# Graph attention stream: one query for two heads, two tiles scored side by side, and a new order on VectorE and ScalarE

**Profiler page.** The page is one execution under the profiler, slowest core; times in us unless marked ns, Lnnn a source line. Parts: engine busy times, 40 slices in busy tenths (PEclk is TensorE's granted clock), DMA queues, the critical chain, the costliest instruction groups (busy, mean ns, idle before and its releaser), DMA issues. The chain is left out here.

```text
span 2666.2 us, 37522 instructions
## 1 busy us (share of the span) xinstructions
PE 2564.8 (96%) x13403; PEld 1311.1 (49%) x13403; DVE 2096.7 (79%) x3205; ACT 1703.1 (64%) x3108; POOL 1412.1 (53%) x382
## 2 busy tenths in 40 slices
PE   7999999999999999999999999999899999999885
PEld 4454555555555545554554545455434445444454
DVE  7988889889889888988989889888373556457357
ACT  5777777777777777777777777777201134344476
POOL 6776777777667677776767767666420100000100
PEclk9999999999999999999999999999899999999898
DMA  4000000000000000000000000000100000000000
GB/s 111 9 13 13 9 9 9 13 9 9 13 9 9 13 9 9 9 13 13 9 13 9 13 13 9 13 9 1 28 1 1 0 1 1 5 5 5 5 5 13
DMA packets 106636, 30.48 MB, mean 11 GB/s; under 512 B 96150, under 2 KB 97238, under 8 KB 106454
## 3 DMA queue, kind: packets, MB, share of 16 engines
q1 hardware_dynamic: 106454, 28.08, 5.4%
HBM read 25.70 MB, written 2.36 MB: 11 GB/s over the span
## 5 line engine op out<-in xcount | busy, mean ns | idle before, releaser
L663 POOL TENSOR_SCALAR st_floor_l<-st_tiles 128x1024 bf16<-128x1024 f32 x288 | 1305.7, 4534 | 523.6 <-DVE st_tiles L427 523.6
L551 ACT ACTIVATE turned<-st_turn 128x512 f32<-128x512 f32 x1152 | 625.2, 599 | 422.9 <-PE st_turn L325 422.8
L427 DVE TENSOR_TENSOR st_tiles<-st_S,graph 128x1024 f32<-128x1024 f32 x576 | 703.6, 1222 | 164.9 <-PE st_S L316 162.8
L544 ACT ACTIVATE st_tiles<-st_tiles,st_neg_max 128x1024 f32<-128x1024 f32 x576 | 667.1, 1158 | 10.7 <-DVE st_neg_max L440 10.4
L325 PEld LDWEIGHTS st_turn<-ident,st_tiles 128*128 128x128 f32 x4608 | 493.3, 141 | 257.4 <-issue 129.6
L325 PE MATMUL st_turn<-ident,st_tiles 128*128 128x128 f32 x4608 | 579.2, 278 | 5.7 <-ACT st_tiles L544 4.6
L316 PE MATMUL st_S<-st_x_t,st_q 64*128 64x512 f32 x2048 | 510.1, 615 | 1.9 <-ACT st_q L557 1.2
L348 PE MATMUL st_mix<-turned,x_cur 128*64 128x512 f32 x2048 | 495.9, 605 | 0.0
L440 DVE CUSTOM_DVE_ANT_0 st_tiles<-st_tiles,st_floor_e 128x1024 f32<-128x1024 f32 x288 | 352.7, 1225 | 7.6
L440 DVE CUSTOM_DVE_ANT_0 st_tiles<-st_tiles,st_floor_l 128x1024 f32<-128x1024 f32 x288 | 351.2, 1219 | 0.0
L348 PEld LDWEIGHTS st_mix<-turned,x_cur 128*64 128x64 f32 x2048 | 124.2, 136 | 329.8 <-issue 287.1
(11 more groups left out here) (172 smaller groups left out, 2172.7 us busy)
## 6 DMA issues: line engine op xcount, KB each, us to landing
st_scale<-st_scratch SPq DMA_DIRECT2D x128, 128.0 KB, 3.7
graph<-in_adj SPq DMA_DIRECT2D x8, 512.0 KB, 8.7
x_cur<-in_x SPq DMA_DIRECT2D x8, 256.0 KB, 5.0
out<-x_cur SPq DMA_DIRECT2D x8, 256.0 KB, 2.6
la_w<-in_L_gnn_weight SPq DMA_DIRECT2D x6, 256.0 KB, 4.4
st_scratch<-st_row_inv SPq DMA_DIRECT2D x64, 4.0 KB
st_head_w<-in_L_gnn_Wh SPq DMA_DIRECT2D x2, 256.0 KB, 4.0
st_out_w<-in_L_gnn_W_out SPq DMA_DIRECT2D x1, 256.0 KB, 10.8
```

The lines of the kernel that those rows point to most:

```text
L427: dve.tensor_tensor(tiles[:, t % RING, :], S[:, slot, :], k["graph"][:, i, :], ALU.mult).then_inc(taken[slot], 1)
L544: act.activation(tiles[:, t % RING, :], tiles[:, t % RING, :], ACT.Exp, bias=neg_max[:, u % 4, i:i + 1], scale=-1.0, accum_out=row_sum[:, ...
L551: act.activation(weights_t[:, u % 2, g * TPH:(g + 1) * TPH, at(0, i, P)], bank.rearrange("p (t n) -> p t n", t=TPH), ACT.Copy).then_inc(fr ...
L663: pool.tensor_scalar(floor_l[:, p % 2, :], tiles[:, late(p) % RING, :], 0.0, NEG_HEADS, ALU.is_equal, ALU.mult).then_inc(floor_l_in, 1)
```

**Old kernel.**

| | before |
|---|---|
| time, median of 3 | 2667.16 us |
| the profiled execution's own time | 2667.97 us |
| its span | 2666.2 us |
| TensorE matmuls busy | 2564.8 us (96%) |
| TensorE weight loads busy | 1311.1 us (49%) |
| VectorE busy | 2096.7 us (79%) |
| ScalarE busy | 1703.1 us (64%) |
| GpSimd busy | 1412.1 us (53%) |
| granted TensorE clock, mean | 0.986 of full speed |

**Task.**

```python
def gat_layer(x, graph, W, b):            # x [8, 1024, 64], graph [1024, 1024] of 0 and 1
    h = x @ W
    s = jnp.einsum('bnd,bmd->bnm', h, h) * graph
    s = jnp.where(s == 0.0, -1e16, s)
    a = jax.nn.softmax(s, axis=2)
    return jnp.einsum('bnm,bmd->bnd', a, h) + b
heads = jax.vmap(lambda W, b: gat_layer(x, graph, W, b))(Wh, bh)     # 8 heads, W [64, 128]
cat = jnp.moveaxis(heads, 0, 2).reshape(B, N, H * D)
out = gat_layer(leaky_relu(cat), graph, W_out, b_out)                # W_out [1024, 64]
return leaky_relu(out)
```

**Patch.** One query matmul pair now makes the queries of two heads: the lower 64 output partitions hold one head's, the upper 64 the other's, and the order of the two is swapped between the two halves of the columns. The query is made for even heads only. x^T is kept whole (1024 columns) on both halves of the partitions. The two tiles of a turn now belong to the two halves of a unit's rows and are scored in one call: for each half of the columns one matmul on the lower partitions (early tile) and one on the upper (late tile). An output attention takes its stationary operand from the sums of the heads and writes the copied sums into x^T. VectorE does both products first, then `take_mixed`, `flooring`, the rest, and both maxima; ScalarE evicts the turned early tile ahead of both exponentials.

```diff
@@ -134,9 +135,15 @@
...
 
+    def half_of(u, side):
+        return side ^ (units[u][2] % 2 if kind(u) == HEAD else 0)
+
+    def duo(u):
+        return heads_before[u] // 2
+
     def tile_of(t):
         p = t // 2
-        return p // STEPS_IN, 2 * (p % STEPS_IN) + (1 - t % 2)
+        return p // STEPS_IN, p % STEPS_IN + TPH * half_of(p // STEPS_IN, t % 2)
 
...
@@ -153,7 +160,7 @@
...
             return "values", u
-        if j == 1 and kind(u + 1):
+        if j == 1 and (kind(u + 1) == OUTPUT or kind(u + 1) == HEAD and units[u + 1][2] % 2 == 0):
             return "query", u + 1
...
@@ -170,7 +177,7 @@
...
 
-    take_banks(("x_t", 0), 1)
+    take_banks(("x_t", 0), 2)
     take_banks(("query", 0), 2)
...
@@ -182,7 +189,7 @@
...
         if name:
-            take_banks((name, u), 1 if name in ("x_t", "values") else 2)
+            take_banks((name, u), 1 if name == "values" else 2)
 
...
@@ -196,11 +203,11 @@
...
         head_w, out_w = sb("head_w", [P, HEADS, HID]), sb("out_w", [P, HEADS, C])
-        gram, head_b = sb("gram", [P, HEADS, P]), sb("head_b", [P, HEADS])
+        gram, head_b = sb("gram", [P, HEADS // 2, 2, C]), sb("head_b", [P, HEADS])
         bias = sb("bias", [P, C])
-        x_t = sb("x_t", [P, 2, HALF])
+        x_t = sb("x_t", [P, 2, N])
         sums = sb("sums", [P, 4, HALF])
-        q = sb("q", [P, 2, N])
+        q = sb("q", [P, 2, 2, HALF])
         tiles = sb("tiles", [P, RING, N])
...
@@ -210,7 +217,7 @@
...
         y = sb("y", [P, NT, C])
-        paired = sb("paired", [P, TPH, 2, C])
+        paired = sb("paired", [P, NT, 2, C])
         scratch = nc.dram_tensor("st_scratch", [2, N], F32, kind="Internal").ap()
...
@@ -277,26 +284,29 @@
...
             def query(u):
-                xs = x_t[:, batch(u) % 2, :] if kind(u) == HEAD else sums[:, batch(u) % 4, :]
                 if kind(u) == HEAD:
-                    wait_taken(pe, "x_t", units.index((HEAD, batch(u), 0)), 0)
-                    pe.wait_ge(grams_in, 2)
+                    for half in range(2):
+                        wait_taken(pe, "x_t", units.index((HEAD, batch(u), 0)), half)
+                    pe.wait_ge(grams_in, 8)
+                    for half in range(2):
+                        rows = slice(half * C, (half + 1) * C)
+                        bank, full = bank_for("query", u, half)
+                        pe.matmul(bank, gram[rows, units[u][2] // 2].rearrange("p a c -> p (a c)"),
+                                  x_t[rows, batch(u) % 2, at(0, half, HALF)], start=True, stop=True).then_inc(full, 1)
                 else:
                     wait_taken(pe, "out", units.index((HEAD, batch(u), HEADS - 1)), 0)
-                for half in range(2):
-                    rows = slice(half * C, (half + 1) * C)
-                    bank, full = bank_for("query", u, half)
-                    if kind(u) == HEAD:
-                        pe.matmul(bank, gram[rows, units[u][2], :], xs[rows, :], start=True, stop=True).then_inc(full, 1)
-                    else:
-                        pe.matmul(bank, k[f"dup{half}"][:, :], xs, start=True, stop=True).then_inc(full, 1)
+                    for half in range(2):
+                        bank, full = bank_for("query", u, half)
+                        pe.matmul(bank, k[f"dup{half}"][:, :], sums[:, batch(u) % 4, :], start=True, stop=True).then_inc(full, 1)
 
...
                 pe.wait_ge(paired_in, batch(u) + 1)
-                bank, full = bank_for("x_t", u, 0)
-                for t in range(TPH):
-                    last = pe.transpose(bank[:, at(0, t, P)], paired[:, t].rearrange("p a c -> p (a c)"), k["ident"][:, :])
-                last.then_inc(full, 1)
+                for half in range(2):
+                    bank, full = bank_for("x_t", u, half)
+                    for t in range(TPH):
+                        last = pe.transpose(bank[:, at(0, t, P)], paired[:, half * TPH + t].rearrange("p a c -> p (a c)"),
+                                            k["ident"][:, :])
+                    last.then_inc(full, 1)
 
...
@@ -304,18 +314,22 @@
...
 
-            def score(t):
-                u, i = tile_of(t)
-                slot, n = t % 2, t // 2
-                xs = x_t[:, batch(u) % 2, :] if kind(u) == HEAD else sums[:, batch(u) % 4, :]
-                for half in range(2):
-                    wait_taken(pe, "query", u, half)
-                wait_count(pe, taken[slot], n)
-                for half in range(2):
-                    rows = slice(half * C, (half + 1) * C)
-                    last = pe.matmul(S[:, slot, at(0, half, HALF)], q[rows, u % 2, at(0, i, P)], xs[rows, :],
-                                     start=True, stop=True)
-                last.then_inc(scored[slot], 1)
+            def score(p):
+                u, j = p // STEPS_IN, p % STEPS_IN
+                for half in range(2):
+                    wait_taken(pe, "query", u - 1 if kind(u) == HEAD and units[u][2] % 2 and kind(u - 1) == HEAD else
+                               u - 2 if kind(u) == HEAD and units[u][2] % 2 else u, half)
+                for side in range(2):
+                    wait_count(pe, taken[side], p)
+                for half in range(2):
+                    for side in range(2):
+                        rows = slice(side * C, (side + 1) * C)
+                        own = (q[rows, duo(u) % 2, half_of(u, side), at(0, j, P)] if kind(u) == HEAD
+                               else sums[rows, batch(u) % 4, at(0, j, P)])
+                        last = pe.matmul(S[:, side, at(0, half, HALF)], own, x_t[rows, batch(u) % 2, at(0, half, HALF)],
+                                         start=True, stop=True)
+                        if half:
+                            last.then_inc(scored[side], 1)
 
...
@@ -383,13 +397,12 @@
...
                     pe.wait_ge(w_taken, h // 4 + 1)
-                last = pe.matmul(S[:, h // 4, HALF + (h % 4) * P:HALF + (h % 4 + 1) * P], wt[:, h, :], wt[:, h, :],
+                last = pe.matmul(S[:, h // 4, HALF + (h % 4) * C:HALF + (h % 4 + 1) * C], wt[:, h, :], wt[:, h, 0:C],
                                  start=True, stop=True)
...
             query(0)
-            score(late(0))
-            score(early(0))
+            score(0)
             for p in range(END):
...
@@ -400,8 +413,7 @@
...
                 if p + 1 < TOTAL:
-                    score(late(p + 1))
-                    score(early(p + 1))
+                    score(p + 1)
                 if 0 <= p - GRAPH_FROM < TPH:
...
@@ -505,28 +517,31 @@
...
                 dve.wait_ge(grams_mm, g + 1)
-                dve.tensor_copy(gram[:, 4 * g:4 * g + 4, :],
-                                S[:, g, HALF:N].rearrange("p (h d) -> p h d", h=4)).then_inc(grams_in, 1)
+                for side in range(2):
+                    rows = slice(side * C, (side + 1) * C)
+                    grams = S[rows, g, HALF:HALF + 4 * C].rearrange("p (k a c) -> p k a c", k=2, a=2)
+                    for a in range(2):
+                        dve.tensor_copy(gram[rows, 2 * g:2 * g + 2, a, :], grams[:, :, a ^ side, :]).then_inc(grams_in, 1)
             for p in range(END):
...
                     product(late(p))
+                if p < TOTAL:
+                    product(early(p))
+                if j == 1 and kind(u - 2):
+                    take_mixed(u - 2)
+                if p < TOTAL:
+                    flooring(p)
+                if j == 3 and kind(u - 2) == OUTPUT:
+                    take_output(u - 2)
+                if j == 3 and kind(u - 2) == HEAD:
+                    add_heads(u - 2)
                 if 1 <= p <= TOTAL:
                     maximum(late(p - 1))
-                if p < TOTAL:
-                    product(early(p))
-                if j == 3 and kind(u - 2) == OUTPUT:
-                    take_output(u - 2)
-                if p < TOTAL:
-                    flooring(p)
-                if j == 3 and kind(u - 2) == HEAD:
-                    add_heads(u - 2)
                 if p < TOTAL:
...
                     inverse(u - 1)
-                if j == 1 and kind(u - 2):
-                    take_mixed(u - 2)
                 if p in NORM_FROM:
...
@@ -554,11 +569,15 @@
...
                     bank, free = wait_filled(act, "query", u, half)
-                    act.activation(q[:, u % 2, at(0, half, HALF)], bank, ACT.Copy).then_inc(free, 1)
+                    if kind(u) == HEAD:
+                        act.activation(q[:, duo(u) % 2, half, :], bank, ACT.Copy).then_inc(free, 1)
+                    else:
+                        act.activation(x_t[:, batch(u) % 2, at(0, half, HALF)], bank, ACT.Copy).then_inc(free, 1)
 
             def take_x(u):
-                bank, free = wait_filled(act, "x_t", u, 0)
-                act.activation(x_t[:, batch(u) % 2, :], bank, ACT.Copy).then_inc(free, 1)
+                for half in range(2):
+                    bank, free = wait_filled(act, "x_t", u, half)
```

(12 more changed lines are left out.)

**Forecast.** The prediction took TensorE's matmuls to bound the attention stream. It summed 2667 - 30 (queries) + 5 (transposes) + 5 (delayed output multiplication) = 2647 us, and said 2645 for evictions saved, range 2630 to 2664.

**Outcome.** New time over old: 0.9936, so faster.

The kernel after takes 2650.23 us, median of four runs (2649.51 to 2651.45), against 2667.73 us for the kernel before (four runs, 2665.2 to 2668.74). The ratio is 0.9936, with a 95% interval of 0.9919 to 0.9954: 17.5 us, or 0.64%, faster.

What follows compares the result with a forecast made beforehand.

Steps and rivals of the forecast that it cites:

- the queries saved: TensorE's stream: sixty-four queries become 32, each holding TensorE 0.95 us to the next start, so 30 us goes.
- more transposes of x: TensorE: four more transposes per batch at 0.164 us each, 32 in all, adding 5 us.
- a delayed output multiplication: Turns with extra VectorE work but no query: eviction before the output multiplication slips, 0.15 us in half the heads, 5 us.
- evictions saved: ScalarE: 64 query evictions go, which may give a little more, taking the forecast from 2647 to 2645 us.
- The fear of VectorE's later start: VectorE, 100 us slack: 0.8 us later start returning in half of 288 turns costs 115 us, about 2757; slower given 0.11.
- 940 of 940 us busy: Stretch from 60 to 1000 us: TensorE's matmuls cover every microsecond, so TensorE bounds the attention stream.

**Why the prediction was right, and where its terms were off.**

The forecast was 2645 us, between 2630 and 2664; the kernel took 2650.23 us, faster by 17.5 us (ratio 0.9936, 0.9919 to 0.9954). The sum behind it was 30 us for the queries saved, less 5 us for more transposes of x and 5 us for a delayed output multiplication, and 2 us more for evictions saved. That it came out about 5 us from the measured time is in part luck: the 5 us in front of the output multiplication did not come, and 5.0 us in the ramp, the stretch before the stream's first mixing, were not in the sum.

**The main cause is the one it named: half of the queries leave a TensorE that has nothing else to wait for.** Start to start, the head queries behind the first mixing cost 58.25 us before and 28.62 us after. With every query multiplied a second time, and nothing else changed, the kernel took 2677.95 us, 27.7 us more than the kernel after and 10 us more than the kernel before. With every query evicted a second time instead, 35.6 us more of ScalarE, it took 2649.4 us, as without, so the 2 us for evictions saved had nothing behind them. With the new order alone in the kernel before it took 2670.65 us, no gain (2666.48 us without it on that chip).

**The query was oversized.** The forecast took 0.95 us per query, the distance from the start of a multiplication of that form to the next start, and came to 30 us. But a scoring that a mixing follows holds TensorE for 1.917 us, and one that a query follows for 1.821 us (means of 150 and 29 cases after). Scoring and query use the array in the same shape (64 rows by 128 columns), the mixing in another (128 by 64). The same 0.10 us shows in front of the turning (128 by 128) behind a mixing, 1.868 us, against 1.768 us where the output multiplication of its own shape follows. So the query had spared its neighbour 0.096 us, and its removal is worth 0.955 - 0.096 = 0.86 us. The doubled queries show the same: 1.81 us for two pairs, 0.86 us for the second. For 32 queries that is 27.5 us instead of 30; the "scoring, mixing, turning" sum rises by 2.91 us, close to 31 x 0.096 = 2.98.

The page "TensorEngine Tiling (Array Packing)" of the Trainium skill, section Tiling Modes, says "Mode switching requires drain". The trace agrees as far as the price goes: with a change of shape the next start comes about 0.10 us later here; that a drain is what takes this time, no run shows. It also says that tiles of the array work independently of each other, and the trace agrees: the two half-array matmuls of a query hold TensorE for 0.955 us, the two full-array matmuls of an output attention, with as many columns, for 1.91 us.

**The transposes of x were a little oversized.** The forecast had 0.164 us for each additional one, 5 us in all; the seven batches behind the ramp rose from 4.10 to 7.15 us, 0.109 us each.

**The loss in front of the output multiplication did not come.** The forecast had 5 us, as the late VectorE would delay the exponential and the eviction that the output multiplication needs. From the start of a mixing to the output multiplication behind it, where that wait would lie, it is 1.767 us before and 1.768 us after.

**The ramp was left out of the sum, and it cost 5.0 us, as much as either of the two losses that were in it.** The first mixing starts at 54.80 us instead of 49.78. The forecast looked at the loop and never at its first turns. There TensorE runs at its lower clock level: the first query takes 2.08 us instead of 1.13 and the first scoring 3.79 instead of 1.99, behind waits of 1.20 and 1.23 us. Where the granted clock is recorded in that stretch, in a run with the same start, it reads 0.50, that is 1.2 instead of 2.4 GHz. The first query also starts 1.17 us later (15.96 instead of 14.79 us), but that belongs to this execution: the multiplications of the weights ahead of it took 3.52 us, while in the five other runs with these same multiplications they took 1.90 us and the first query started at 14.49 to 15.13 us. With transposes put into the pauses both are fast, the first mixing starts at 51.63 us, and the kernel takes 2647.06 us. The waits alone do not decide it: the kernel before waits 0.87 and 1.23 us in the same places and stays fast, while with nothing but the new order put into it, and waits of 0.88 and 1.23 us, most of its first scoring runs at a granted clock of 0.50. What tips it stays open. What remains, 1.9 us, is seen beside a second spell at half clock, in the second scoring, which waits 2.66 us since both products have to be done; that no run took away, so its share was not measured.

**The last 1.8 us are no effect of the change that can be told.** From the stream's last multiplication to the end of the span it is 785.7 us before and 787.5 us after, with the same code; six other runs show 785.5 to 788.2 us.

**The fear of VectorE's later start was right in kind, wrong in where it would bite, and the new order is what keeps it away.** The forecast's way to the slow side was that VectorE's later start, with only a tenth of its time free, comes back in the turns. With the order of before on VectorE and ScalarE and everything else of the change kept, the kernel took 2724.73 us, 74.5 us more. TensorE then waited not at the scoring but, for half of this, in the middle of turning the early tile, 23.2 us in 53 places between 100 and 1800 us, until VectorE had added up the sums of the heads and with it freed one of three shared banks; 17 us more lay in front of the mixing, until VectorE had taken the mixed values. With only ScalarE's order put back it took 2708.22 us: the late maximum now comes late, ScalarE waits for it in front of the exponential, and the banks that the query and the back multiplications need are emptied after that; queries then hold TensorE 59.60 us instead of 28.62. So the joint scoring of two tiles needs at least ScalarE's new order; whether it needs VectorE's beside it was not run. The orders gain nothing by themselves, but with ScalarE's or both put back the change loses two to three times what the queries bring.

**One piece of the evidence was weaker than it was taken for.** The forecast read "940 of 940 us busy" as proof that TensorE never waits. The kernel with ScalarE's old order shows 939.82 of 940 us and is 58 us slower than the kernel after: a query's four records are shown as 2.15 us long instead of 1.02, its wait for a bank inside them. The page "Perfetto Trace Analysis" of the Trainium skill, section Identifying the Most-Contended Engine, says that matmul busy share is no good measure of how close a kernel is to roofline, because pipelined matmuls look smaller in the trace. This trace shows another weakness of the same number: a wait counted as matmul time. That TensorE was in fact packed before is borne out by the equal distances from start to start (turning 1.93 to 1.94 us in 202 turns behind a mixing), not by the busy share.

**What to carry to other kernels.**

Where one engine is packed, the worth of work taken from it is the distance between starts with and without it, neighbours included, and not its own length; a neighbour of the same array shape may have been cheaper for it. When a change makes a consumer start later, look for the shared buffers that it frees last, here three banks that all side work goes through, and look on every engine at what stands in front of the work that frees them: with VectorE's new order alone, the wait moved to ScalarE's evictions. And read the first turns of a pipeline separately: this one lost 5 us there, and 3.2 of them came back when twenty useless transposes filled two pauses of 1.2 us.

**What the runs showed of the hardware that was not expected.**

A change of the array's shape from one float32 matmul to the next costs about 0.10 us of TensorE (1.917 against 1.821 us for the same scoring, 1.868 against 1.768 us for the same mixing).

GpSimd's `floor_l`, an instruction that the change does not touch, takes 4.54 us in the kernel before and 3.63 us after, whatever else differs: 3.63 us too with the new order alone in the kernel before and with ScalarE's old order, 4.54 us with the old order on both engines. So it follows VectorE's order. Others go the other way: GpSimd's addition of the output bias takes 1.34 us with the old and 2.25 us with the new order. The traces show what runs beside them. Between 100 and 1700 us of the kernel before, each of the 250 `floor_l` read begins 0.16 to 0.18 us after VectorE's maximum of a late tile has begun; of the 254 in the kernel after, 253 begin while VectorE is at its products. The addition takes 2.25 us where it begins 0.1 us into a maximum, and 1.34 us where it begins 1.02 us into one, when that is almost over (a maximum takes 1.22 us). For both instructions the longer time is 0.91 us more. No run moved one of them alone, so this is an association. No time above is put down to it, since VectorE waits for GpSimd in neither kernel's list of waits between 100 and 1800 us.

In the profile of the kernel after the granted clock reads 1.00 from 16 to 22 us, where the records take twice their usual time; its first entry that is lower stands at 26 to 28 us (0.75). At the very start of a span the lengths of known instructions are the better witness.
